# Value projection of the second chunk moved from the tail of one pass of the expert stage into the front of the next

## The edit

The projection of the values of chunk 1 leaves the tail of passes 0, 1 and 2. TensorE computes it in the next pass, behind the transposes of the retrieved chunks and ahead of the transposes of the normed ones, into banks 6 and 7. VectorE adds its bias between the norm of chunk 0 and the sum and norm of chunk 1. The last pass keeps its own at its tail. The values of chunk 1 are still read from the same buffer; the store of these values, and the stores of keys and queries behind it in SyncE's queue, are issued after the new place. Two waits on TensorE guard the banks.

```diff
--- before.py
+++ after.py
@@ -726,15 +726,25 @@
                         i = pe.matmul(ps[:, bank, :], w[:, k, m * P:(m + 1) * P], x[:, k, :], start=(k == 0), stop=(k == KH - 1))
                     return i
 
+                def values(n, j):
+                    for s in range(ST):
+                        for k in range(KH):
+                            i = pe.matmul(pair_tm(n)[:, s, :], c_xnT[j][:, k, s * P:(s + 1) * P], w1["v"][:, k, :], start=(k == 0), stop=(k == KH - 1))
+                    i.then_inc(C["vp"], 1)
+
                 for j in range(2):
                     pe.wait_ge(cq_in[j], it * 16 + 16)
                     feature_major(j, w0["1"], c_q[j]).then_inc(C["z1"], 1)
                 for j in range(2):
                     done("h1", j)
+                    if it and j == 0:
+                        pe.wait_ge(C["vst"], it * 2 - 1)
                     feature_major(2 + j, w0["2"], c_h[j]).then_inc(C["z2"], 1)
                 for j in range(2):
                     done("r", j)
                     turn_fm_to_tm(j, c_h[j]).then_inc(C["rT"], 1)
+                if it:
+                    values(3, 1)
                 def gate(j):
 
                     pe.wait_ge(C["xnT"], it * 4 + (j + 1))
@@ -753,6 +763,8 @@
                 gate(0)
                 pe.wait_ge(C["xn"], it * 4 + 2)
                 done("lgT", 0)
+                if it:
+                    pe.wait_ge(C["vst"], it * 2)
                 turn_tm_to_fm(3, c_xn[1]).then_inc(C["xT"], 1)
                 gate_by_token(0)
                 gate(1)
@@ -793,12 +805,6 @@
 
                     pe.wait_ge(C["ropeP"], it * 4 + (2 * j + i + 1))
 
-                def values(n, j):
-                    for s in range(ST):
-                        for k in range(KH):
-                            i = pe.matmul(pair_tm(n)[:, s, :], c_xnT[j][:, k, s * P:(s + 1) * P], w1["v"][:, k, :], start=(k == 0), stop=(k == KH - 1))
-                    i.then_inc(C["vp"], 1)
-
                 def norms(n, j):
                     for i in range(2):
                         pe.wait_ge(C["sq"], it * 4 + (2 * j + i + 1))
@@ -822,8 +828,9 @@
                 project(0, 1, 0)
                 roped(0, 1)
                 project(1, 1, 1)
-                done("vst", 0)
-                values(2, 1)
+                if it == NC // 2 - 1:
+                    done("vst", 0)
+                    values(2, 1)
                 done("nq", 0)
                 norms(3, 1)
                 roped(1, 0)
@@ -1422,11 +1429,27 @@
                     silu(it, 2, j)
                     ready("h1", j)
                     dve.tensor_tensor(c_h[j], c_h[j], c_zs[j], ALU.add).then_inc(C["r"], 1)
+                def values(n, j, bank):
+                    dve.wait_ge(C["vp"], n * 2 + (j + 1))
+                    dve.wait_ge(ck_out[j], n * KV_OUT + KV_OUT)
+                    for s in range(ST - 1):
+                        dst = vst[j][:, s, :].rearrange("p (h w) -> p h w", w=VW)[:, :, DK:VW]
+                        dve.tensor_tensor(dst, pair_tm(bank)[:, s, :].rearrange("p (h d) -> p h d", d=DK),
+                                          bv1.rearrange("p (h d) -> p h d", d=DK), ALU.add)
+                    dst = vst[j][:, ST - 1, :].rearrange("p (g h w) -> p g h w", g=NG, h=GH)[:, :, :, DK:VW]
+                    src = pair_tm(bank)[:, ST - 1, :].rearrange("p (g h d) -> p g h d", g=NG, h=GH)
+                    add = bv1.rearrange("p (g h d) -> p g h d", g=NG, h=GH)
+                    dve.tensor_tensor(dst[:, :, 0:GH - 1], src[:, :, 0:GH - 1], add[:, :, 0:GH - 1], ALU.add)
+                    i = dve.scalar_tensor_tensor(dst[:, :, GH - 1], src[:, :, GH - 1], POW_HI, bv_own[:], ALU.mult, ALU.add)
+                    i.then_inc(C["vst"], 1)
+
                 for j in range(2):
                     ready("rT", j)
                     dve.wait_ge(cx_in[j], it * 48 + 48)
                     chained(dve.tensor_tensor(c_x[j], c_x[j], pair_tm(j), ALU.add), "x1", j)
                     layer_norm(C["ln"], it * 4 + j, j, [c_x[j]], [c_xn[j]], C["xn"])
+                    if it and j == 0:
+                        values(it - 1, 1, 3)
 
                 for j in range(2):
                     mx, sm, ri, wz, ws = red[j]
@@ -1490,20 +1513,6 @@
                     dve.tensor_tensor(dst[j][:, 0, :], tA[0], tB[0], ALU.subtract)
                     dve.tensor_tensor(dst[j][:, 1, :], tA[1], tB[1], ALU.add).then_inc(C["rope"], 1)
 
-                def values(j):
-                    ready("vp", j)
-                    dve.wait_ge(ck_out[j], it * KV_OUT + KV_OUT)
-                    for s in range(ST - 1):
-                        dst = vst[j][:, s, :].rearrange("p (h w) -> p h w", w=VW)[:, :, DK:VW]
-                        dve.tensor_tensor(dst, pair_tm(2)[:, s, :].rearrange("p (h d) -> p h d", d=DK),
-                                          bv1.rearrange("p (h d) -> p h d", d=DK), ALU.add)
-                    dst = vst[j][:, ST - 1, :].rearrange("p (g h w) -> p g h w", g=NG, h=GH)[:, :, :, DK:VW]
-                    src = pair_tm(2)[:, ST - 1, :].rearrange("p (g h d) -> p g h d", g=NG, h=GH)
-                    add = bv1.rearrange("p (g h d) -> p g h d", g=NG, h=GH)
-                    dve.tensor_tensor(dst[:, :, 0:GH - 1], src[:, :, 0:GH - 1], add[:, :, 0:GH - 1], ALU.add)
-                    i = dve.scalar_tensor_tensor(dst[:, :, GH - 1], src[:, :, GH - 1], POW_HI, bv_own[:], ALU.mult, ALU.add)
-                    i.then_inc(C["vst"], 1)
-
                 def norms(j):
                     dve.wait_ge(C["np"], it * 4 + (2 * j + 1))
                     dve.tensor_reduce(kmax[:, 2 + j:3 + j], ps[0:H, 6, :], AX.X, ALU.max).then_inc(km_n, 1)
@@ -1515,13 +1524,14 @@
 
                 rope(0, 0, c_kr, "1kp")
                 rope(0, 1, c_qr, "1qp")
-                values(0)
+                values(it, 0, 2)
                 norms(0)
                 rope(1, 0, c_kr, "1kp")
                 rope(1, 1, c_qr, "1qp")
-                values(1)
                 if it < NC // 2 - 1:
                     first_layer(it + 1, 0)
+                else:
+                    values(it, 1, 2)
                 norms(1)
 
             dve.wait_ge(C["absq"], 1)
```

## The program it belongs to

```python
x = L0_attn_x
x = x + _L0_attn_ref(_layernorm(x), ...)      # memory: gradients, AdamW, then retrieval
x = x + _L0_ffn_ref(_layernorm(x), ...)       # softmax gate, experts
x = x + _L1_attn_ref(_layernorm(x), ...)      # attention
x = x + _L1_ffn_ref(_layernorm(x), ...)       # x @ sign(W).T

# retrieval
for W, b in params:
    h = h + jax.nn.silu(h @ W + b)
# experts
for e in range(E):
    out = out + weights[:, e:e + 1] * (x @ expert_w[e] + expert_b[e])
# attention, projections
q, k, v = (split_heads(x @ Wq + bq), split_heads(x @ Wk + bk), split_heads(x @ Wv + bv))
q, k = _rope(q), _rope(k)
```

## Where the time went without the edit

| | before |
|---|---|
| median of 3 runs | 2773.59 us (2770.94 to 2774.68) |
| the profiled execution's own time | 2769.02 us |
| its span | 2767.2 us |
| PE busy | 2597.5 us (94%) |
| DVE busy | 2223.2 us (80%) |
| ACT busy | 1971.2 us (71%) |
| POOL busy | 181.1 us (7%) |
| mean granted TensorE clock | 0.972 |
| bias of the values, L1498, 6 instructions from 590 to 725 us | 408 ns each |
| projection of the values, L799, 128 instructions | 379 ns each |

### Profiler output for the unedited kernel

How to read it: one execution, slowest core, us unless ns; L and a number is a source line. 1 busy time by engine, 2 the same in 40 slices (tenths; PEclk the granted TensorE clock), 3 DMA queues, 4 the chain that set the end, 5 groups by cost and what they waited for, 6 DMA issues and landing times.

```text
span 2767.2 us, 62924 instructions
## 1 busy us (share of the span) xinstructions
PE 2597.5 (94%) x27180; PEld 1079.7 (39%) x27180; DVE 2223.2 (80%) x4039; ACT 1971.2 (71%) x1568; POOL 181.1 (7%) x90
## 2 busy tenths in 40 slices
PE   6999889797877999999999999999999999999997
PEld 3555434343433333333333333333333333333346
DVE  4555667676767898899889988998899889988985
ACT  2222112121212999999999999999999999999972
POOL 2001102121303000000000000000000000000101
PEclk9999889898988999999999999999999999999999
DMA  4000101212114411121001111101022100000322
GB/s 125 31 31 21 33 26 52 90 56 82 66 57 69 114 25 19 35 48 23 12 12 34 38 19 34 25 15 21 19 48 38 19 12 17 16 11 12 103 81 81
DMA packets 101240, 115.35 MB, mean 42 GB/s; under 512 B 12553, under 2 KB 79379, under 8 KB 100883
## 3 DMA queue, kind: packets, MB, share of 16 engines
q1 hardware_dynamic: 99653, 110.21, 15.7%
q10 hardware_dynamic: 1302, 1.05, 0.1%
HBM read 68.78 MB, written 42.43 MB: 40 GB/s over the span
## 4 chain that ended last, share of the span: by engine, by line
PE 83%; DVE 11%; issue 2%; ACT 2%; DMA 1%; SPq 0%; DVEq 0%; ACTq 0%
PE ps L840 32%; PE ps L857 31%; PE ps L629 7%; PE ps L773 7%; PE ps L702 2%; PE ps L610 1%; DVE room L1486 1%; PE ps L967 1%; ACT room L1016 1%; DVE room L1315 1%; DVE ln_stats L1250 1%; PE ps L742 1%; PE ps L784 1%; DVE room L1271 1%; DVE room L1321 1%
## 5 line engine op out<-in xcount | busy, mean ns | idle before, releaser
L1146 ACT ACTIVATE room<-ps 128x1536 f32<-128x1536 f32 x1280 | 1758.5, 1456 | 23.0 <-PE ps L840 9.1
L840 PE MATMUL ps<-room 99*32 99x512 bf16 x16384 | 1070.2, 380 | 14.3 <-DMA room<-shq 14.0
L857 PE MATMUL ps<-room 128*32 128x512 f32 x8192 | 1059.2, 593 | 4.4 <-DVE room L1565 2.7
L840 PEld LDWEIGHTS ps<-room 99*32 99x32 bf16 x16384 | 386.5, 95 | 944.9 <-ACT room L1146 583.1
L1554 DVE SCALAR_TENSOR_TENSOR room<-room 128x512 f32<-128x512 f32 x1024 | 710.9, 694 | 35.0
L1016 ACT ACTIVATE room<-ps 128x1024 f32<-128x1024 f32 (+2 forms) x81 | 74.0, 933 | 472.7 <-PE ps L610 446.1
L857 PEld LDWEIGHTS ps<-room 128*32 128x32 f32 x8192 | 245.7, 110 | 218.8 <-DVE room L1565 3.2
L629 PE MATMUL ps<-room 128*128 128x512 f32 x640 | 300.1, 624 | 28.6 <-DVE room L1416 9.0
L1542 DVE TENSOR_SCALAR room<-ps 128x512 f32<-128x512 f32 x256 | 174.2, 681 | 95.4 <-PE ps L840 94.3
L773 PE MATMUL ps<-room 128*128 128x512 f32 x512 | 226.5, 600 | 6.6 <-DVE room L1471 6.6
L629 PEld LDWEIGHTS ps<-room 128*128 128x128 f32 x640 | 125.4, 201 | 187.6 <-issue 154.4
(11 more groups left out here) (153 smaller groups left out, 1322.8 us busy)
## 6 DMA issues: line engine op xcount, KB each, us to landing
room<-q_parts SPq DMA_DIRECT2D x192, 64.0 KB
room<-k_parts SPq DMA_DIRECT2D x24, 384.0 KB
room<-in_L_attn_x SPq DMA_DIRECT2D x16, 512.0 KB, 4.0
v_scratch<-room SPq DMA_DIRECT2D x8, 1024.0 KB, 5.1
room<-v_scratch SPq DMA_DIRECT2D x8, 1024.0 KB, 11.0
attn_scratch<-room SPq DMA_DIRECT2D x256, 32.0 KB, 1.7
room<-attn_scratch SPq DMA_DIRECT2D x16, 512.0 KB, 8.3
k_parts<-room SPq DMA_DIRECT2D x48, 128.0 KB, 3.5
```

The source lines that it names most:

```text
L840: mm = pe.matmul(ps[VW * c:VW * (c + 1), bank, :], k_sb[par][0:QKROWS, h, keys], q_sb[j][0:QKROWS, h, :], start=True, stop=True)
L857: mm = pe.matmul(ps[VW * h:VW * (h + 1), ACC, :], v_sb[par][:, t, h * VW:(h + 1) * VW], prob[:, place(t * GH + h), :], start=(t == 0), sto ...
L1146: act.activation(prob[:, ring:ring + SIZE, :], ps[:, bank:bank + SIZE, :], ACT.Exp, scale=DK ** -0.5).then_inc(exp_s, 1)
```

## Forecast, written ahead of the run

VectorE, not TensorE, was taken to set the ends of a pass; the moved bias adds 4.4 us over three passes and clock effects nearly cancel: 2773.6 + 4.4 = 2778.0 us, range 2770 to 2785 us.

## Measured

About level: a run takes 0.43% more time than it did.

| | before | after |
|---|---|---|
| median | 2773.2 us (2769.71 to 2774.68, 5 runs) | 2784.89 us (2784.67 to 2785.24, 5 runs) |
| profiled execution, its span | 2769.02 us, 2767.2 us | 2784.89 us, 2783.1 us |
| PE busy | 2597.5 us | 2607.5 us |
| DVE busy | 2223.2 us | 2223.3 us |
| ACT busy | 1971.2 us | 1971.3 us |

The changed kernel takes 1.0043 times the time of the one before, with a 95% interval of 1.0032 to 1.0054: it is slower by 11.7 us. The two profiled spans stand 15.9 us apart. The same 27180 matmuls keep TensorE busy for 10.0 us longer.

A forecast was written before the change was run, and what follows sets the result against it.

The forecast's parts named there:

- VectorE sets the end of the tail: Tail of the expert stage: TensorE's 3.62 us projection does not set its end; the next matmul waits 0.53 us for VectorE.
- the projection's leaving brings the next matmul forward by nothing: Tail: without the 3.62 us value projection, the first memory layer starts no earlier, as it waits for VectorE's rotary step.
- the bias costs nothing at the tail and 1.46 us a pass between the norms: VectorE: bias hidden by the sigmoid wait at the tail, but 1.46 us longer in each of three passes when moved, 4.4 us.
- VectorE's wait at the tail: VectorE's wait for ScalarE's sigmoid at the tail, forecast to grow from 0.42 to 1.88 us without the bias.
- the projection fits the gap ahead of the first norm: TensorE's 3.62 us projection fits its 5.08 us wait ahead of 639.67 us; at 1.2 GHz, 7.2 us, overrunning by about 2 us.
- the gains and losses of the clock would nearly cancel: Overrun of about 2 us at the slow clock, its earlier return and a lower clock at the tail: taken as nearly cancelling.
- The loss at the tail: A lower TensorE clock at the tail, idle about 3 us before the memory layer; counted within the near cancelling, no separate size.
- The other side of the balance: Gap before chunk 0's normed transposes: the projection placed there may bring TensorE's clock back earlier; counted within the near cancelling.
- the way to a faster kernel that the prediction gave as its strongest: Filled gap keeps 2.4 GHz through both gate products: 3 us a pass, 9 against 4.4 us, about 2769 us; faster 0.12.

## Looking back

### Why the prediction missed the size

The main cause of the measured 11.7 us is TensorE's granted clock; the bias on VectorE's chain is the second. Between the two traces, 13.4 us are lost in the changed stage: 4.1 us by the bias in its new place, 5.4 us in the first memory layer behind the emptied tail, where the clock is 0.51 (1.2 GHz) instead of 1.00 (2.4 GHz), and 3.6 us in and behind the second transposes, where it is 0.50. Each cause was also set up alone in the kernel before: against 2773.07 us over 28 runs it took 2780.15 us, 7.1 us more, with the tail's projection left out and done nowhere else, and 2777.85 us, 4.8 us more, with the work of the bias done a second time between the norms. Both figures hold what the clock did further on. With idle time at the tail and ahead of the second transposes filled by matmuls of no use, the changed kernel took 2769.35 us instead of 2784.89 us. Part of these 15.5 us is gain that the kernel before did not have either: the gate product of chunk 1, 3.52 us before, took 1.88 us.

- **That VectorE sets the end of the tail, and the projection's leaving brings the next matmul forward by nothing, was right.** The first memory layer waited for VectorE's rotary step before (0.53 us) and after (2.99 us), and the experts and the rest of the pass took as long as before (278.62 us in three passes, before 278.28 us).
- **That the bias costs nothing at the tail and 1.46 us a pass between the norms was right.** It measured 1.37 us a pass, 4.1 us in all. VectorE's wait at the tail, forecast to grow from 0.42 to 1.88 us, grew to 3.50 us, since the matmuls that it hangs on had become slower.
- **That the projection fits the gap ahead of the first norm was right.** It took 3.6 to 5.2 us there, and the transposes behind it still waited for VectorE, 0.8 to 2.5 us. The fit was close: with useless matmuls put in at the tail, the moved projection took 5.4 and 5.8 us at two boundaries, and VectorE's bias had to wait for it.
- **That the gains and losses of the clock would nearly cancel was wrong, and this is the step that failed.** It had no row behind it but two transposes at different speeds. The loss at the tail had been named, with idle time of about 3 us, and given no price. It is 1.79 us a pass: 16 matmuls went from 7.10 to 8.80 us in each of the three, and VectorE's next sum took 2.18 us where it took 1.91 us. Leaving the tail's projection out, and doing nothing else, cost the same 1.79 us a pass. Putting useless matmuls in its place in the changed kernel took the 16 back to 7.11 us; of the 5.4 us the whole kernel kept 2.5 us (2782.37 us), as other stretches of that trace ran slower.
- **The other side of the balance fell where it gives nothing back.** The filled gap ahead of the transposes of chunk 0 did bring the clock back early at two of the three boundaries: the gate product of chunk 0 went from 3.19 to 1.88 us. But this product and the transposes ahead of it run while VectorE norms chunk 1, so the path did not shorten (21.16 us for the stretch ahead of the transposes of normed chunk 0, before 21.12 us; the next one grew by just the bias). TensorE then, in the third pass for example, stood idle for 4.34 us in place of 0.77 us, 2.2 us of that by being done sooner and 1.4 us by the bias, and the clock was at 0.50 when the transposes on the path started: 12 of them took 2.49 us, before 1.44 us. At the third boundary the gate product of chunk 0 stayed at 3.17 us, and the 12 transposes took 2.49 us too. That is the way to a faster kernel that the prediction gave as its strongest, and it did start; it ended one wait too soon. Its price was too high as well: with both gaps filled the stretch from the transposes of chunk 1 to the experts took 1.6 us a pass less than before, not an estimated 3 us, since the gate product of chunk 0 is not on the path.

The Trainium skill, "TensorE: Matmul & The Clock Gate", section "What's actually happening", says that the throttled clock is the default and activity releases it; this case's trace agrees, with 0.51 behind the emptied tail and 1.00 behind the filled one. The same page, section "HAM oscillation — how this bites in real kernels", says that a loop which idles between its bursts pays for the slow clock anew in every turn; the trace agrees, with 8.80 us in each of three passes.

The medians differ by 11.7 us and the profiled spans by 15.9 us: the profiled execution of the kernel before, 2769.02 us, lay 4.2 us below its median, that of the changed kernel on it. The executions of the kernel before range from 2766.11 to 2777.18 us, and the clock's state in stretches that the change does not touch differs between traces: with useless matmuls at the tail, the first memory layer of the second pass began at 477.44 us, against 474.32 us before, ahead of anything that the kernels do differently, and a stretch of experts stood at a clock of 0.69. The 2.5 us behind the stage in the two spans were not traced to a cause. They lie in the last 120 us, where the clock read 0.97 and then 0.89, before 1.00 and 0.91.

### What to carry to other kernels

Work taken from an engine that is waiting anyway is not free to take when it is TensorE: look at what keeps its clock up, and price the matmuls behind the new idle time at the slow level, out of rows at both levels. A filled gap helps only if the fast clock lasts until a matmul on the path; follow it to the next wait. Where a kernel's tail has to idle, a few matmuls of no use are a cheap trial: here they turned 2784.89 us into 2769.35 us.

### What the runs showed of the hardware

Behind the emptied tail the clock did not fall in the idle time but after it. The idle 3 us were logged at 1.00 and the fall came as the matmuls started again, at one of the three boundaries 1.2 us later, so that the whole price fell on work (3.38 us busy of 3.40 us, at 0.51). Ahead of the transposes of chunk 1, at the boundary shown above, it fell inside the 4.34 us of idle time, 1.3 us before they started. In the kernel before it fell at about 648.8 us, in 0.77 us of idle time between 12 transposes and the gate product:

```profile
646.00:649.00 3.00, 1.51 (x13) 1.25 (x14) 1.23 (x6) 1.59 (x2) 0.00 (x0) 0.97 0.00 0
649.00:652.00 3.00, 3.00 (x4) 0.30 (x4) 0.00 (x0) 0.00 (x0) 0.00 (x0) 0.50 0.00 0
```

Nor does the length of the idle time alone decide at which clock the next matmuls run. With the bias done twice, TensorE stood idle for 1.77 us at two boundaries, behind the same 3.58 us of gate product: the 12 transposes behind it took 1.43 us at one and 2.49 us at the other. Leaving 48 matmuls out made the kernel slower by 7.1 us. What sets the moment at which the clock falls or returns was not tested.
